# Products of a constant tile in the idle stretches of TensorE

### What does this kernel compute?

```python
x = x + tanh(g_xattn[0]) * relative_attention(layernorm(x), ctx)      # 16 heads of 8, causal
x = x + tanh(g_ffn[0])   * swiglu_experts(layernorm(x))               # 8 experts, top 2, 512 hidden
x = x + tanh(g_xattn[1]) * attention(layernorm(x), ctx)               # one head of 128
x = x + tanh(g_ffn[1])   * quantized_ffn(layernorm(x))                # scales from max|x| and max|h|
x = x + tanh(g_xattn[2]) * masked_attention(layernorm(x), ctx) @ WO   # 16 heads of 8
x = x + tanh(g_ffn[2])   * gelu_experts(layernorm(x))                 # 8 experts, top 1, 256 hidden
x = x + tanh(g_xattn[3]) * perceiver_attention(ctx, layernorm(x))     # 8 heads of 64, 512 keys
x = x + tanh(g_ffn[3])   * low_rank_experts(layernorm(x))             # 8 experts of rank 32, top 2
```

### Which lines change?

A new function issues `n` products of the constant tile `ones` with itself (128x128 by 128x128, float32) into the first 128 columns of a bank. Nobody reads the result, and no semaphore is raised. It is called at ten places of TensorE's program; the one between the loops of the quantized feed-forward runs twice, with 46 and then 18 products. At the very start a wait for the constant tile is added.

```diff
+            def keep_busy(n, bank):
+                for _ in range(n):
+                    nc.tensor.matmul(bank[:, 0:P], ones[:], ones[:], start=True, stop=True)
...
             def attention(layer):
...
+                    if layer == 3 and i == 2:
+                        keep_busy(6, OB[0])
                     if i < n:
                         scores(layer, i)
...
+            pe.wait_ge(pool_consts, 2)
+            keep_busy(9, SC[0])
             loaded(pe, "front")
             first_queries(0)
             keys_half("k0", wk0, 0)
             first_queries(1)
             first_queries(2)
+            keep_busy(8, SC[0])
             pe.wait_ge(es_ready, 1)
...
             attention(0)
+            keep_busy(14, SC[0])
             turn_rows(1, "ln1")
...
             turn_rows(3, "ln3")
             emptied(pe, "wdrow.0")
+            keep_busy(32, SC[0])
             pe.wait_ge(xq_ready, 1)
...
             for n in range(2):
+                keep_busy((46, 18)[n], MB[0])
                 pe.wait_ge((hq_ready0, hq_ready1)[n], 1)
...
             loaded(pe, "wq2", "wo2")
+            keep_busy(18, SC[0])
             turn_rows(4, "ln4")
             queries("q2", wq2[:], "ln4")
+            keep_busy(30, SC[0])
             turn_rows(5, "lnc", ctxr)
             attention(2)
...
+            keep_busy(14, SC[0])
             turn_rows(6, "ln5")
...
                     .then_inc(misc_ready, 1)
+            keep_busy(9, SC[0])
             pe.wait_ge(rope_done, 4)
```

### What did one profiled run look like?

One profiled execution on the slowest core, in us unless ns is written; L12 is line 12 of the kernel. 1 busy time (PEld: TensorE's weight loads), 2 busy tenths in 40 slices (PEclk: granted clock), 3 DMA queues, 4 the chain that ended last, 5 costly groups with the idle time before them and its releaser, 6 DMA issues.

```text
span 845.8 us, 12642 instructions
## 1 busy us (share of the span) xinstructions
PE 704.0 (83%) x3938; PEld 536.2 (63%) x3938; DVE 598.4 (71%) x1664; ACT 409.0 (48%) x858; POOL 331.2 (39%) x336
## 2 busy tenths in 40 slices
PE   4878997898889998533799977877979999999993
PEld 2667997666667675411699965544327777777772
DVE  6445788578887775767899967998752266666674
ACT  3556774455555654331466624333553344555530
POOL 2213222397789971101000004776352234444321
PEclk9988999799999998865699988999995599999996
DMA  4997996363311000001500024200400000000000
GB/s 148 281 288 229 298 297 194 85 186 91 90 64 38 0 14 12 1 0 32 144 1 2 1 73 147 76 25 1 100 0 1 1 1 4 4 5 5 4 4 6
DMA packets 45180, 62.47 MB, mean 74 GB/s; under 512 B 6178, under 2 KB 26746, under 8 KB 43962
## 3 DMA queue, kind: packets, MB, share of 16 engines
q1 hardware_dynamic: 45114, 61.67, 24.3%
HBM read 43.24 MB, written 16.32 MB: 70 GB/s over the span
## 4 chain that ended last, share of the span: by engine, by line
PE 50%; DVE 17%; POOL 10%; issue 9%; ACT 3%; POOLq 0%; DVEq 0%; ACTq 0%
PE ps L1649 8%; PE ps L1677 8%; PE ps L1669 7%; POOL PT L635 4%; PE ps L1638 4%; POOL hl_more L657 3%; POOL hl L657 2%; PE ps L1768 2%; PE ps L1640 2%; PE ps L1639 2%; PE ps L1770 2%; PE ps L1769 2%; DVE PR L1301 2%; DVE hl L1309 2%; DVE PT L1114 2%
## 5 line engine op out<-in xcount | busy, mean ns | idle before, releaser
L734 ACT ACTIVATE PR<-Sx,smin 128x256 f32<-128x256 f32 (+1 forms) x264 | 102.3, 447 | 58.4 <-DVE smin L1099 56.8
L1649 PE MATMUL ps<-in_front,PR 128*128 128x128 f32 x656 | 110.9, 295 | 2.0 <-ACT PR L734 2.0
L1669 PE MATMUL ps<-v,PT 128*128 128x96 f32 x768 | 105.1, 282 | 6.6 <-DVE PT L1114 6.4
L635 POOL TENSOR_TENSOR PT<-PR,arenaA 128x512 f32<-128x512 f32 x64 | 94.1, 1477 | 37.4 <-DVE PR L1301 34.9
L1669 PEld LDWEIGHTS ps<-v,PT 128*128 128x128 f32 x768 | 98.3, 200 | 10.1 <-DVE PT L1114 9.9
L1649 PEld LDWEIGHTS ps<-in_front,PR 128*128 128x128 f32 x656 | 78.1, 150 | 30.3 <-issue 25.4
L1309 DVE TENSOR_TENSOR hl<-PT,hh 128x512 fp32r<-128x512 f32 x64 | 68.8, 1074 | 36.4 <-ACT hh L852 30.4
L1114 DVE COPY PT<-ps 128x512 f32<-128x512 f32 x132 | 90.4, 685 | 5.7 <-PE ps L1649 5.3
L734 ACT ACTIVATE PR<-ps,smin 128x512 f32<-128x512 f32 x64 | 43.9, 687 | 97.6 <-DVE smin L1105 70.6
L1105 DVE TENSOR_REDUCE smin<-ps 128x1 f32<-128x512 f32 x64 | 43.3, 678 | 65.3 <-PE ps L1640 65.3
L587 POOL TENSOR_TENSOR rstd<-veps,mhalf 128x4 f32<-128x4 f32 x16 | 16.4, 1026 | 156.4 <-DVE veps L1035 156.4
(11 more groups left out here) (311 smaller groups left out, 1517.5 us busy)
## 6 DMA issues: line engine op xcount, KB each, us to landing
relpos<-arenaB SPq DMA_DIRECT2D x48, 256.0 KB, 4.5
arenaB<-relpos SPq DMA_DIRECT2D x48, 256.0 KB, 4.2
arenaA<-cwd SPq DMA_DIRECT2D x14, 512.0 KB, 5.2
ring<-in_f_dram SPq DMA_DIRECT2D x24, 256.0 KB, 3.8
arenaA<-qpd SPq DMA_DIRECT2D x24, 192.0 KB
arenaA<-kpd SPq DMA_DIRECT2D x24, 192.0 KB
ring<-in_g_dram SPq DMA_DIRECT2D x16, 128.0 KB, 2.2
qpd<-ring SPq DMA_DIRECT2D x8, 192.0 KB, 2.7
```

Of the source, the lines that this page charges most:

```text
L635: nc.gpsimd.tensor_tensor(PT[:, j % 2, :], PR[:, j % 2, :], cwB[:, e, 512 * n:512 * n + 512], ALU.mult).then_inc(m["scaled"], 1)
L734: ins = nc.scalar.activation(PR[:, u % 2, k * w:(k + 1) * w], src[:, k * w:(k + 1) * w], ACT.Exp, bias=smin[:, u % 2, k:k + 1], scale=-1.0)
L1649: ins = nc.tensor.transpose(TP[u % 2][:, P * k:P * k + P], PR[:, u % 2, P * k:P * k + P], ident[:])
L1669: ins = nc.tensor.matmul(OB[grp % 2][:, 9 * hh:9 * hh + WIDE], pt, v9[:, a:a + WIDE], start=(jt == 0), stop=(jt == last))
```

### How long did it take before?

| what | value |
|---|---|
| median of 3 runs | 852.4 us (850.61 to 854.36) |
| profiled execution, its time and its span | 847.66 us, 845.8 us |
| mean granted clock of TensorE | 0.909 |
| TensorE matmul busy | 704.0 us (83%) |
| VectorE busy | 598.4 us (71%) |
| TensorE on the chain that ended last | 50% of the span |
| TensorE's longest waits, us in total | norm rows 14.6 (9 times), scaled hidden values 11.2 (once), context rows 8.6 (once), quantized x 7.7 (once) |

### What did the forecast say?

The prediction took stage starts to be bound by TensorE waiting on other engines, then often working at half clock. Its sum was 852.4 - 17 (last attention) - 7 (other pauses) = 828 us, range 816 to 847 us.

### Faster or slower?

Change in run time: -3.1%.

The changed kernel takes 825.02 us in the median of four runs (824.52 to 827.56), against 851.5 us before (849.75 to 854.36): a ratio of 0.969, with a 95% interval of 0.966 to 0.973. The profiled execution took 824.68 us with a span of 822.9 us, 23.0 us less than the one of before (847.66 us).

The account below looks back on a forecast made before the run.

Parts of the forecast that it names:

- Nine units gain 1.92 us each, 17 us: Last attention: at full clock units start 2.35 us apart instead of 4.27 us, saving 17 us over nine units.
- The six products ahead of the third unit keep the clock up: Start of the last attention: six products inside the 1.54 us pause ahead of unit 2 hold the clock, gaining 17 us.
- The pause of 2.00 us might alone let the clock fall, for 846 us: Start of the last attention: in-between case, the 2.00 us pause alone still drops the clock; about 846 us.
- A product costs 0.28 us at most at half clock, and half of that at full clock: Cost of one added product, from four transposes in 1.11 us at half clock; six cost 0.8 us at full clock.
- The bound of 12.8 us for 46 at half clock: Longest fill, 46 products: at most 12.8 us at half clock, in a wait of 11.2 us.
- The other pauses bring some 7 us: Pauses of 4 to 11 us ahead of other stages: less TensorE work at half clock behind them, some 7 us in all.
- four places: Near 150, 390, 412 and 500 us, behind pauses: savings of 2 to 4 us each where the clock holds.
- Products run past the ends of their waits, for 857 us: Several stage starts: clock falls anyway, half-clock products delay the chain by 5 us; slower by over 0.5% given 0.04.
- the term of the last attention: Last attention: the 17 us forecast from nine units gaining 1.92 us each at full clock.
- The stronger rival: Last attention: its earlier start, from gains further up, shifts it to where the clock doesn't fall; no chance given.

### Why was the prediction right, and where its terms were off?

The main cause of the measured 26.5 us (851.5 to 825.0 us) is TensorE's clock in the last attention. Before the change TensorE paused there twice at the start, for 2.00 and 1.54 us, its granted clock fell from 1.00 to 0.50, and it then worked without a gap at 0.50 for some 40 us. With products in the two pauses the clock stays at 1.00, and the stage is 18.0 us shorter. With these fifteen products alone the kernel took 827.1 us, with all others but these 846.7 us, against 852.7 us with none.

- **Nine units gain 1.92 us each, 17 us.** Right. Units of the last attention (blocks of 128x512 scores) followed each other in 2.35 us instead of 4.27 us, and the stage, from GpSimd's first instruction for its keys to VectorE's last output tile, went from 196.7 to 178.7 us, 18.0 us. Before the change TensorE had no idle time from 634 to 673 us, at a granted clock of 0.50. At 1.00 it still had none from 640 to 650 us (busy 10.00 us of 10 in both kernels), so no other engine took over the limit there, and the shorter matmuls became shorter units.
- **The six products ahead of the third unit keep the clock up.** Right in the runs made. With only these six the kernel took 831.9 us (four runs, 828.5 to 834.4 us), and in the profiled one the granted clock stayed at 1.00 over the pause of 2.00 us that was left open.
- **The pause of 2.00 us might alone let the clock fall, for 846 us.** Not in the changed kernel, since the change puts nine products into just that pause, which the prediction overlooked. But the fear was sound: with the fifteen products left out and all others kept, the profiled execution lost its clock 0.8 us after this pause, before the second one had begun, and took 846.7 us. So whether the six alone always suffice stays open. The nine alone don't: the kernel with only them took 845.5 to 849.7 us in seven of eleven runs and 828.0 to 832.4 us in four.
- **A product costs 0.28 us at most at half clock, and half of that at full clock.** Wrong. It was sized by float32 transposes, which the trace records as one matmul each. A float32 product is recorded as two; nine of them took from 623.83 to 626.02 us, 0.24 us each at full clock, and the eight ahead of the first relative scores 3.62 us, 0.45 us each, at half clock. The six take 1.54 us and not 0.8 us, and so fill the whole pause instead of half of it, and the 46 take 10.4 us and not 6. The bound of 12.8 us for 46 at half clock was too low too: at 0.45 us each they would take some 21 us, an estimate, but the granted clock was 1.00 there. Nothing in the quantized feed-forward became later for that: TensorE's waits of 7.7 and 11.2 us left 0.5 and 1.0 us of idle time behind the products, and the next real matmuls started no later than before.
- **The other pauses bring some 7 us.** Too high by the traces, at the upper end by the run times. The prediction named four places at 2 to 4 us each, which would be 8 to 16 us, and took 7. In the stretch from the maximum over `x` to the last attention's first key pair, where five of the other calls stand with 158 products, the profiled executions without these take 276.2 to 276.8 us and those with them 273.2 to 274.8 us, so 1.4 to 3.6 us. By the medians the 189 products are worth 2.1 us on top of the last fifteen (827.1 to 825.0 us) and 6.0 us without them (852.7 to 846.7 us; the interval of the ratio, 0.991 to 0.998, is 2 to 8 us). Half clock was read as more lost time than it was: between 350 and 416 us the granted clock rose from 0.61 to 0.95, but TensorE had had only 26.4 us of work in those 66 us, and waited in the rest of them for the norms, maxima and roundings of VectorE and ScalarE. The products ahead of the first router, and those at the start of the program, bring nothing that shows: the change without these 31 took 826.5 us, beside 825.0 us with them, with intervals that overlap almost wholly.
- **Products run past the ends of their waits, for 857 us.** This didn't happen: behind each of the nine fills ahead of the last attention TensorE still waited, 0.5 to 1.8 us.

So the time, forecast at 828 us, came out at 825 us, and that it came so close is in part luck: by the traces the term of the last attention was 1 us too small, that of the other pauses 3 to 6 us too large, and a remainder that no term named made up for it. By the profiled executions the change is worth 23.0 us, by the medians 26.5 us. Some of the rest can lie in the last attention too, since it took 196.7, 197.6 and 199.8 us in three executions in which the clock fell, but how it is split is not settled.

The stronger rival was that the last attention keeps its clock because it starts 4.2 us earlier. It doesn't hold: with only the six products the stage started at 628.3 us, as before the change (628.4 us), and took 178.6 us at full clock. With the fifteen products left out and all others kept, it started 1.8 us earlier than before, at 626.6 us, the clock fell at about 629.2 us, and the stage took 197.6 us.

### What carries over to other kernels?

Look for the stage in which TensorE has no idle time and a granted clock of 0.5, and at the pauses just ahead of it: here filling them took 18 us off the stage, and six products in one of them did so in the profiled one of the four runs with them alone. Where TensorE mostly waited (it worked 26.4 us of the 66 from 350 to 416 us, at a granted clock of 0.61), less was to be had: 1.4 to 3.6 us by the traces for 158 products over three such stages. Size the filler by the same kind of instruction: at full clock a float32 product took 0.24 us here and a float32 transpose of the same size 0.12 us (four from 638.37 to 638.86 us in the changed kernel; two matmul records against one). Time such a change over many runs: with one of the two pauses left open, the one of 1.54 us, one program had two times.

### What did the runs show of the hardware that was not expected?

- Work without a gap left the granted clock at 0.50 for a long time: in the kernel before for about 41 us, from 633.5 to 674.4 us, and in the two experiments in which it fell there for about 44 and 48 us (629.2 to 673.6, 630.8 to 678.6 us). In the changed kernel, where TensorE entered the same units at 1.00, the clock stayed there (1.00 from 626 to 680 us). In the three kernels in which it fell the clock came back 1 to 7 us after the first transposes of a finished output tile (673.26, 671.99 and 671.60 us) had joined the units; whether they ended the half clock wasn't tried.
- The length of a pause didn't decide alone. The pause of 2.00 us was harmless in all four runs with only the six products, but in the kernel without the fifteen the clock fell 0.8 us behind it, with the second pause still to come. Behind nine products that filled it, the pause of 1.54 us cost some 17 us in seven of eleven runs. What tells these executions apart isn't shown.
- The clock differed between executions where nothing had been changed. Behind the first experts, the kernel before had it at 0.61 in two stretches, and the one with only the fifteen late products at 1.00, in the same part of the program; the maximum over `x` came at 351.6 and at 349.8 us. The lines are of before, then of that experiment:

```profile
322.00:326.00 4.00, 3.75 (x20) 3.44 (x19) 3.10 (x14) 1.18 (x5) 0.00 (x0) 0.61 0.00 0
...
330.00:334.00 4.00, 3.35 (x4) 0.87 (x3) 0.06 (x1) 1.82 (x3) 0.00 (x0) 0.61 0.00 0
```

```profile
322.00:326.00 4.00, 3.25 (x25) 2.62 (x23) 3.15 (x15) 1.82 (x8) 0.13 (x1) 1.00 0.00 0
...
330.00:334.00 4.00, 3.18 (x12) 1.73 (x10) 0.37 (x3) 1.71 (x3) 0.00 (x0) 1.00 0.00 0
```
